# A graph layer on one core: edge places read from the running sum, two-byte selection masks, statistics four tiles ahead, two buffers for transposed h, remainders on GpSimd

## The chip, the cores and the metric

The kernel runs on one core of a Trainium2 chip. The metric is device time in microseconds (us), lower is better. Engines are called by the profile's names: PE (TensorE), DVE (VectorE), ACT (ScalarE), POOL (GpSimd), SP (SyncE, which here only issues transfers).

## The reference

One message-passing layer over 3125 nodes (256 features) and 53125 edges (16 attributes), hidden width 512:

```
h        = relu(layernorm(x))
messages = relu([h[i], h[j], edge_attr] @ mW1 + mb1) @ mW2 + mb2      # i = src, j = dst of the call
agg      = segment_sum(messages, i)
out      = x + h + relu([h, agg] @ uW1 + ub1) @ uW2 + ub2
```

## The kernel before

**Tiling.** Nodes are cut into NT = 25 tiles of NP = 125. Edges are laid out as 125 partitions x EC = 425 columns and belong to one of 25 buckets, the node tile of their end point. The kernel first sorts the edges by bucket, writes sorted records to DRAM, and then works through 240 pairs of 128 records.

**Stage one (0 to about 182 us).** DVE works out where each edge goes. `hot` is a 25 x 425 map per partition (one row a bucket, 1 where the edge is in it), made by five `compare` calls. `count` runs a running sum over it (`run`). From the sums at the end of every GC = 15 columns (a group; NG = 29 groups) come the counts per bucket and group, `cells_b`, which PE sums over partitions. DVE turns the totals into starts, adds offsets to `run`, multiplies by `hot` and sums over the 25 rows (`positions`, in five slices), which gives each edge's place; then it works out the DRAM rows (`block_row`). Meanwhile SP zeroes the record area in ten parts (`zero_part`, 1584 KB each), one ahead of each node tile's transfers, and the first FRONT = 14 node tiles are computed: `statistics` and `scales` on DVE (called from `slot`, placed by hand among the ordering work), `std` and `normalise` on ACT, transposes of h on PE, a copy of the transposed h out of PSUM on ACT, then three products (B, U, A) on PE and their copies on ACT. B and U go to DRAM from one buffer each (`B_sb`, `U_sb`), so a copy waits for the store of the tile before it. POOL adds x and h, and subtracts for the low part of A.

**Stage two (about 182 to 470 us).** For each of 29 groups DVE builds 15 selection masks (`onehot`) and `masked`, PE multiplies them (60 products a group), ACT copies the two sorted banks, DVE finishes the row number (`finish_stage`), POOL scatters four blocks to DRAM by indirect transfers. After every second group up to group 21 one more node tile (14 to 24) is computed. Edge attributes are split into three two-byte pieces: `piece1` and `piece2` on ACT, the subtractions between them (`rest1`, and the one ahead of `e3_set`) on DVE. Three buffers hold them.

**Stage three and four** are the pair loop and the output. The change touches neither.

Every engine runs its own list in order; a wait holds all that stands behind it on that engine.

## Time and profile before

| | us |
|---|---|
| median of 3 runs (lowest, highest) | 1387.89 (1382.67, 1390.19) |
| the profiled execution: its time | 1387.84 |
| its span | 1385.8 |
| PE busy | 1242.4 (90%) |
| DVE busy | 1143.2 (82%) |
| ACT busy | 766.5 (55%) |
| POOL busy | 692.4 (50%) |

The shares are averages over stages with different limits, so the stages are read one by one. The profile's time lies 2.0 us above its span.

### The profile page before, as it was taken

What the parts mean: (1) busy time and instruction counts of PE and PEld (TensorE: products, weight loads), DVE (VectorE), ACT (ScalarE), POOL (GpSimd) and SP (SyncE); (2) the same over time, 40 slices, a digit from 0 to 9 for tenths busy, and PEclk for the clock granted to TensorE, in tenths of its full rate; (3) what the DMA queues carried; (4) which work ended last, traced back from release to release, by engine and by line L of the source; (5) the groups of instructions that cost most, each with busy time, mean ns of one, the idle gap of its engine ahead of it and who ended that gap; (6) DMA issues with size and microseconds to landing.
All of it is one profiled execution on the core that took longest, in us unless ns stands there. A gap on an engine that the chain in (4) does not pass through costs nothing.

```text
span 1385.8 us, 30019 instructions
## 1 busy us (share of the span) xinstructions
PE 1242.4 (90%) x6789; PEld 816.6 (59%) x6879; DVE 1143.2 (82%) x2205; ACT 766.5 (55%) x2101; POOL 692.4 (50%) x658
## 2 busy tenths in 40 slices
PE   4776779888888499999999999999999999979998
PEld 2443357667668355555555555555555555459998
DVE  4769997888888399999999999999999999844444
ACT  1323324444444477777777777777777777633332
POOL 1222225666666766666666666666666666500000
PEclk9797889999999799999999999999999999989999
DMA  6764213323322366676666766776666667866400
GB/s 204 253 228 153 80 50 105 111 88 105 103 85 93 102 196 190 195 191 186 197 193 190 193 191 194 191 192 191 191 192 190 194 185 192 168 165 171 126 22 26
DMA packets 122055, 217.29 MB, mean 157 GB/s; under 512 B 20125, under 2 KB 74772, under 8 KB 122010
## 3 DMA queue, kind: packets, MB, share of 16 engines
q0 software_dynamic: 43872, 141.28, 36.0%
q1 hardware_dynamic: 67462, 58.40, 14.8%
q10 hardware_dynamic: 10676, 17.05, 4.0%
q8 instruction: 24, 0.39, 0.1%
q14 instruction: 21, 0.17, 0.0%
HBM read 164.63 MB, written 51.89 MB: 156 GB/s over the span
## 4 chain that ended last, share of the span: by engine, by line
PE 66%; DMA 13%; DVE 10%; issue 5%; ACT 3%; DVEq 2%; POOL 1%; SPq 1%; another core or an unknown queue 0%; ACTq 0%; POOLq 0%
PE ps L1111 12%; PE ps L1121 11%; PE ps L1068 10%; DMA rec<-records 9%; PE ps L1179 7%; PE ps L1113 5%; DVE mid L956 4%; PE ps L1046 4%; PE ps L1124 3%; PE ps L1170 3%; PE ps L1125 3%; PE ps L1052 2%; DMA U_dram<-selb 2%; PE ps L1056 2%; PE ps L1100 2%
## 5 line engine op out<-in xcount | busy, mean ns | idle before, releaser
L485 POOL DMA_INDIRECT mid<-B_dram,rec x480 | 476.6, 993 | 269.0 <-issue 129.3
L1111 PE MATMUL ps<-A,selT 125*128 x960 | 407.4, 505 | 6.0 <-DVE mid L956 3.9
L956 DVE TENSOR_TENSOR mid<-ps,mid 128x512 f32<-128x512 f32 x480 | 322.5, 688 | 26.6 <-issue 10.1
L1111 PEld LDWEIGHTS ps<-A,selT 125*128 125x128 f32 x960 | 175.3, 190 | 167.5 <-issue 155.2
L1121 PE MATMUL ps<-hid,sel 128*125 128x512 f32 x480 | 257.9, 619 | 0.0
L618 ACT ACTIVATE hid<-mid 128x512 f32<-128x512 f32 x240 | 151.8, 633 | 166.0 <-DVE mid L956 166.0
L471 POOL DMA_INDIRECT records<-mid,block_row x114 | 153.5, 1347 | 116.6 <-DVE mid L888 88.2
L895 DVE TENSOR_SCALAR S<-iotaq,S 125x512 bf16<-125x512 f16 (+1 forms) x425 | 150.8, 425 | 35.8 <-PE ps L1068 35.7
L1068 PE MATMUL ps<-tiles,S 125*128 125x208 bf16 x1690 | 156.6, 255 | 13.0 <-DVE tiles L907 7.2
L963 DVE SCALAR_TENSOR_TENSOR hid_lo<-mid,hid_hi 128x512 fp32r<-128x512 f32 x240 | 164.3, 685 | 0.6 <-ACT hid_hi L620 0.4
L948 DVE TENSOR_TENSOR S<-S,ps 125x512 f32 x240 | 162.6, 678 | 1.9 <-PE ps L1125 1.9
L620 ACT ACTIVATE hid_hi<-mid 128x512 fp32r<-128x512 f32 x240 | 151.4, 631 | 20.3 <-DVE mid L956 9.9
L1068 PEld LDWEIGHTS ps<-tiles,S 125*128 125x128 bf16 x1690 | 151.8, 99 | 17.6 <-issue 16.7
L1113 PE MATMUL ps<-w_edge,eT 128*128 128x512 bf16 x391 | 153.4, 392 | 0.0
L1046 PE MATMUL ps<-w_in,hid 128*125 128x512 f32 x100 | 76.0, 903 | 72.1 <-ACT hid L525 72.1
L1124 PE MATMUL ps<-hid_hi,sel 128*125 128x512 f32 x240 | 135.8, 566 | 4.1 <-DVE hid_lo L963 3.9
L937 DVE TENSOR_TENSOR selb<-iotab,rec 128x256 bf16<-128x256 bf16 x240 | 101.8, 424 | 39.5 <-DMA rec<-records 32.7
L1113 PEld LDWEIGHTS ps<-w_edge,eT 128*128 128x128 bf16 x480 | 46.8, 98 | 129.7 <-issue 129.7
L607 ACT CAST selT<-ps 128x256 fp32r<-128x256 f32 x240 | 89.4, 373 | 30.2 <-PE ps L1102 15.9
L616 ACT CAST sel<-selb 128x256 fp32r<-128x256 bf16 x240 | 102.9, 429 | 0.0
L1179 PEld LDWEIGHTS ps<-mid,w_in 128*128 128x128 f32 x800 | 95.0, 195 | 3.3 <-ACT mid L632 2.0
L1179 PE MATMUL ps<-mid,w_in 128*128 128x125 f32 x800 | 95.5, 278 | 1.4 <-ACT mid L632 1.4
(180 smaller groups left out, 1634.4 us busy)
## 6 DMA issues: line engine op xcount, KB each, us to landing
records<-S SPq DMA_DIRECT2D x10, 1584.0 KB, 13.7
rec<-records SPq DMA_DIRECT2D x240, 66.0 KB
mid<-B_dram,rec POOLq DMA_INDIRECT x480
B_dram<-rec ACTq DMA_DIRECT2D x25, 250.0 KB
U_dram<-selb ACTq DMA_DIRECT2D x25, 250.0 KB
late<-U_dram SPq DMA_DIRECT2D x25, 250.0 KB
mid<-in_edge_attr_dram SPq DMA_DIRECT2D x28, 117.2 KB
late<-xh_dram SPq DMA_DIRECT2D x25, 125.0 KB
```

Source lines behind the costliest of these rows:

```text
L471: gp.indirect_dma_start(records[:, :], bass.IndirectOffsetOnAxis(ap=block_row[:, s, k:k + 1], axis=0), staged[:, s % 2, k, :], None).then_ ...
L485: nc.gpsimd.indirect_dma_start(g[:, s, u, :], None, B_dram[:, :], bass.IndirectOffsetOnAxis(ap=rec_i[:, s, u, 0:1], axis=0)).then_inc(gath ...
L618: a.activation(hid[:, s % 2, :], g[:, s, 0, :], ACT.Relu).then_inc(hid_set, 1)
L948: v.tensor_tensor(row, row, S_ps[s % 2], ALU.add).then_inc(S_added, 1)
L956: v.tensor_tensor(g[:, s, u, :], z_ps[:, u, :], g[:, s, u, :], ALU.add).then_inc(z_summed, 1)
L963: v.scalar_tensor_tensor(hid_lo[:, s % 2, :], g[:, s, 1, :], 0.0, hid_hi[:, s % 2, :].bitcast(f32), ALU.max, ALU.subtract).then_inc(lo_set, 1)
L1068: last = mm(o, onehot[:, r, i, k * 128:(k + 1) * 128], masked[:, r, i, :], start=i == 0, stop=i == c - 1)
L1111: mm(z_ps[:, u, :], selT[0:NP, b, u, :], A[:, ds(k, 1), n, :].rearrange("p t h -> p (t h)"), start=n == 0, stop=False)
L1113: mm(z_ps[:, u, :], eT[:, b, u, :], w_edge[:, :], start=False, stop=True).then_inc(z_done, 1)
L1121: mm(S_ps[b], sel[:, b, 0, 0:NP].bitcast(f32), hid[:, b, :], start=True, stop=False)
L1124: mm(S_ps[b], sel[:, b, 1, 0:NP], hid_hi[:, b, :], start=False, stop=False)
L1179: last = mm(ps[:, 3, c * NP:(c + 1) * NP], w_upd[:, k, c * 128:(c + 1) * 128], ST[:, k, 0:NP], start=k == 0, stop=k == KH - 1)
```

## The change

It makes `hot` with 25 two-byte scalar compares instead of five broad four-byte ones, and gets the counts per cell by summing `hot` directly, ahead of any running sum. The offsets are worked out before the running sum and added into the first column of each group, so that the running sum yields the place itself; `positions` goes, and one multiplication and a tree of additions over the 25 rows take its place. `statistics` runs four tiles ahead (eight buffers of `stat`) and `normalise` two. The transposed h has two buffers, and PE transposes tile t + 1 ahead of the products of tile t. The two subtractions on edge attributes (`rest1`, and `piece3`) move from DVE to POOL, and ACT makes `piece2` and `piece1` between the two banks.

```diff
-        stat = sb("stat", [128, 4, 11])
+        stat = sb("stat", [128, 8, 11])
...
+        bucket_h = q_f.bitcast(f16)[:, 0:EC]
...
+        hT_more = eT[:, :, :, :].rearrange("p b u n -> p (b u n)").bitcast(f32).rearrange("p (k n) -> p k n", n=128)
-        hT = carve(128, KD * 128).rearrange("p (k n) -> p k n", n=128)
+        hT = [carve(128, KD * 128).rearrange("p (k n) -> p k n", n=128), hT_more[:, :, :]]
...
-                      ("hot_t", [NP, NT * EC + 1], bf16)),
+                      ("hot_t", [NP, NT * EC + 1], f16)),
...
+            def rest1(s):
+                c = group_cols(s)
+                pool.wait_ge(e1_set, s + 1)
+                e = ea[:, s % 3, 0:c, :]
+                gp.tensor_tensor(e, e, compact[:, s % 3, 0:c, 0:DE], ALU.subtract).then_inc(r1_set, 1)
+
+            def piece3(s):
+                c = group_cols(s)
+                pool.wait_ge(e2_set, s + 1)
+                pool.wait_ge(r1_set, s + 1)
+                e, three = ea[:, s % 3, 0:c, :], compact[:, s % 3, 0:c, :]
+                gp.tensor_tensor(three[:, :, 2 * DE:3 * DE], e, three[:, :, DE:2 * DE], ALU.subtract).then_inc(e3_set, 1)
+
             for t in range(FRONT):
                 node_part(t)
                 if t >= 1:
                     low_A(t - 1)
+                if t == 1:
+                    for i in range(3):
+                        rest1(i)
+                if t == 5:
+                    piece3(0)
+                    piece3(1)
...
+                if s + 2 < NG:
+                    piece3(s + 2)
+                if s + 3 < NG:
+                    rest1(s + 3)
...
+            def copy_hT(t):
+                act.wait_ge(hT_done, t + 1)
+                wait(act, A_done, t - 1)
+                a.copy(hT[t % 2][:, :, 0:NP], ps[:, 0, 0:KD * 128].rearrange("p (k n) -> p k n", n=128)[:, :, 0:NP]
+                       ).then_inc(hT_set, 1)
 
             def node_part(t):
+                if t + 4 < NT:
+                    std(t + 4)
                 if t + 2 < NT:
-                    std(t + 2)
+                    normalise(t + 2)
                 if t + 1 < NT:
-                    normalise(t + 1)
-                act.wait_ge(hT_done, t + 1)
-                wait(act, A_done, t)
-                a.copy(hT[:, :, 0:NP], ps[:, 0, 0:KD * 128].rearrange("p (k n) -> p k n", n=128)[:, :, 0:NP]
-                       ).then_inc(hT_set, 1)
...
+            std(2)
+            std(3)
             piece1(0)
             piece1(1)
             piece1(2)
             for b in range(2):
                 act.wait_ge(upd_stored[b], 16 * (KH // 2))
+            normalise(1)
+            copy_hT(0)
             for t in range(FRONT):
                 if t == 4:
                     piece2(0)
                     piece2(1)
                 node_part(t)
             for s in range(NG):
-                for b in range(banks(s)):
-                    stage_bank(s, b)
+                stage_bank(s, 0)
+                if s + 2 < NG:
+                    piece2(s + 2)
                 if s + 3 < NG:
                     piece1(s + 3)
-                if s + 2 < NG:
-                    piece2(s + 2)
+                if banks(s) > 1:
+                    stage_bank(s, 1)
                 if tile_after(s) is not None:
...
             def slot(t):
-                if t + 1 < NT:
-                    scales(t + 1)
                 if t + 2 < NT:
-                    statistics(t + 2)
-
-            def rest1(s):
-                c = group_cols(s)
-                dve.wait_ge(e1_set, s + 1)
-                e = ea[:, s % 3, 0:c, :]
-                v.tensor_tensor(e, e, compact[:, s % 3, 0:c, 0:DE], ALU.subtract).then_inc(r1_set, 1)
+                    scales(t + 2)
+                if t + 4 < NT:
+                    statistics(t + 4)
...
-            def compare(k):
-                rows = slice(AC * k, AC * (k + 1))
-                v.tensor_tensor(hot[:, rows, :], bucket.rearrange("p (o c) -> p o c", o=1).to_broadcast([NP, AC, EC]),
-                                cols0[0:NP, rows].rearrange("p (a o) -> p a o", o=1).to_broadcast([NP, AC, EC]),
-                                ALU.is_equal).then_inc(buckets_set, 1)
...
-            slot(0)
-            compare(1)
-            compare(2)
-            rest1(0)
-            slot(1)
-            compare(3)
...
-            for k in range(NA):
-                v.tensor_copy(upto_v[:, k, :, 0:NG - 1], runs[:, k, :, GC - 1:GC * (NG - 1):GC])
...
+            link(v.tensor_copy(bucket_h, bucket))
...
+            for a in range(NT):
+                last = v.tensor_scalar(hot[:, a, :], bucket_h, float(a), None, ALU.is_equal)
+            link(last)
+            cells_ag = blocks[0:NP, :].rearrange("p (a g) -> p a g", g=NG)
+            v.tensor_reduce(cells_ag[:, :, 0:NG - 1], hot[:, :, 0:GC * (NG - 1)].rearrange("p a (g c) -> p a g c", c=GC),
+                            AX.X, ALU.add)
+            link(v.tensor_reduce(cells_ag[:, :, NG - 1:NG],
+                                 hot[:, :, GC * (NG - 1):EC].rearrange("p a (o c) -> p a o c", o=1), AX.X, ALU.add))
+            v.tensor_copy(cells_b, blocks[0:NP, :]).then_inc(cells_set, 1)
             scales(0)
+            statistics(2)
...
+            scales(1)
+            statistics(3)
...
+            slot(0)
+            dve.wait_ge(upd_done, KH)
...
+            v.memset(upto[:, :, 0], 0.0)
+            link(v.tensor_tensor(upto[:, :, 1:], offset.rearrange("p (k m) -> p k m", k=NA),
+                                 cells_b.rearrange("p (k m) -> p k m", k=NA), ALU.add))
+            link(v.tensor_tensor(offset.rearrange("p (k m) -> p k m", k=NA), offset.rearrange("p (k m) -> p k m", k=NA),
+                                 upto[:, :, 0:AC * NG], ALU.subtract))
+            hot_first = hot[:, :, 0:GC * (NG - 1) + 1:GC]
+            link(v.tensor_tensor(hot_first, hot_first, off_ag, ALU.add))
+            for k in range(NA):
+                part = slice(AC * k * EC, AC * (k + 1) * EC)
+                link(v.tensor_tensor_scan(run_t[:, part], hot_t[:, part], hot_t[:, part], 0.0, ALU.add, ALU.max))
+                slot(k + 1)
+            link(v.tensor_tensor(hot_first, hot_first, off_ag, ALU.subtract))
+            flat = slice(0, NT * EC)
+            link(v.tensor_tensor(run_t[:, flat], run_t[:, flat], hot_t[:, flat], ALU.mult))
+            slot(6)
+            for n in (12, 6, 3):
+                link(v.tensor_tensor(run[:, 0:n, :], run[:, 0:n, :], run[:, n:2 * n, :], ALU.add))
             slot(7)
+            v.tensor_tensor(run[:, 0, :], run[:, 0, :], run[:, 1, :], ALU.add)
+            link(v.tensor_tensor(run[:, 2, :], run[:, 2, :], run[:, NT - 1, :], ALU.add))
+            link(v.tensor_tensor(pos_f, run[:, 0, :], run[:, 2, :], ALU.add))
...
-            def positions(g0, g1):
-                c0, c1 = g0 * GC, min(g1 * GC, EC)
-                full = min(g1, NG - 1)
-                cf = full * GC
-                part = run[:, :, c0:cf].rearrange("p a (g c) -> p a g c", c=GC)
-                    last = v.tensor_tensor(
-                        part[:, rows], part[:, rows],
-                        off_ag[:, rows, g0:full].rearrange("p a (g o) -> p a g o", o=1).to_broadcast(
-                            [NP, NA, full - g0, GC]), ALU.add)
...
-                link(v.tensor_tensor(run[:, :, c], run[:, :, c], hot[:, :, c], ALU.mult))
-                v.tensor_reduce(pos_f[:, c], run[:, :, c].rearrange("p a c -> p c a"), AX.X, ALU.add)
...
-            slot(13)
+            slot(10)
+            slot(11)
...
+            slot(12)
+            slot(13)
...
-                if 1 <= s and s + 1 < NG:
-                    rest1(s + 1)
-                dve.wait_ge(e2_set, s + 1)
-                e, three = ea[:, s % 3, 0:c, :], compact[:, s % 3, 0:c, :]
                 link(v.tensor_copy(compact_i[:, s % 3, 0:c, 24:26], meta_i[:, GC * s:GC * s + c, :]))
-                v.tensor_tensor(three[:, :, 2 * DE:3 * DE], e, three[:, :, DE:2 * DE], ALU.subtract).then_inc(e3_set, 1)
                 dve.wait_ge(e3_set, s + 1)
...
+            def transpose_h(t):
                 pe.wait_ge(h_set, t + 1)
                 wait(pe, hT_set, t)
                 for k in range(KD):
                     last = nc.tensor.transpose(ps[:, 0, k * 128:k * 128 + NP], h_t[t % 2][:, k * 128:(k + 1) * 128],
                                                ident[0:NP, 0:NP])
                 last.then_inc(hT_done, 1)
+
+            def node_part(t):
+                if t + 1 < NT:
+                    transpose_h(t + 1)
                 pe.wait_ge(hT_set, t + 1)
                 wait(pe, B_set, t)
                 for k in range(KD):
-                    last = mm(ps[0:NP, 1, :], hT[:, k, 0:NP], w_dst[:, k, :], start=k == 0, stop=k == KD - 1)
+                    last = mm(ps[0:NP, 1, :], hT[t % 2][:, k, 0:NP], w_dst[:, k, :], start=k == 0, stop=k == KD - 1)
...
-            node_part(0)
-            for t in range(1, 6):
-                node_part(t)
...
-            for t in range(6, FRONT):
+            transpose_h(0)
+            for t in range(FRONT):```

Two places of the order in which the engines take their instructions. First DVE near its start, ahead of the first `scales` (the reciprocal on `stat`); `hot_t` is the map, `S` holds the edge lists. Before:

```order
L725 CAST S<-S 125x425
L729 TENSOR_TENSOR hot_t<-S,mid 125x2125
L684 RECIPROCAL stat<-stat 125x1
L685 SCALAR_TENSOR_TENSOR stat<-stat 125x1
L741 CAST S<-S 17x512
```

After:

```order
L752 CAST S<-S 125x425
L753 CAST S<-S 125x425
L756 TENSOR_SCALAR hot_t<-S 125x425 x25
L759 TENSOR_REDUCE S<-hot_t 125x25x28
L761 TENSOR_REDUCE S<-hot_t 125x25
L763 CAST mid<-S 125x725
L717 RECIPROCAL stat<-stat 125x1
L718 SCALAR_TENSOR_TENSOR stat<-stat 125x1
L709 BN_STATS stat<-S 125x6
L711 BN_AGGR stat<-stat 125x2
L767 CAST S<-S 17x512
```

All 25 masks and the sums over them now stand ahead of the first scale, where one block of five did; the splitting of the edge weights (`17x512`) comes after.

Then POOL, around the scatters of two groups (`records<-mid,block_row`) with a node tile between them. Before:

```order
L471 DMA records<-mid,block_row 30208x264 x8
L445 TENSOR_TENSOR S<-S,hid 125x256
L450 TENSOR_TENSOR A<-A 125x512
L471 DMA records<-mid,block_row 30208x264 x8
L445 TENSOR_TENSOR hid<-hid 125x256
```

After:

```order
L446 TENSOR_TENSOR S<-S,hid 125x256
L451 TENSOR_TENSOR A<-A 125x512
L464 TENSOR_TENSOR mid<-mid 125x15x16
L457 TENSOR_TENSOR mid<-mid 125x240
L495 DMA records<-mid,block_row 30208x264 x4
L464 TENSOR_TENSOR mid<-mid 125x15x16
L457 TENSOR_TENSOR mid<-mid 125x240
L495 DMA records<-mid,block_row 30208x264 x4
```

Two subtractions of 240 elements a partition now stand ahead of each group's four scatters.

## Rows read from the trace of the kernel before

**Rows 1.** Busy time by stretch: stretch, length, busy us of PE, PEld, DVE, ACT, POOL, clock, DMA share, GB/s.

```profile
37.00:182.00 145.00, 107.20 (x381) 59.97 (x381) 124.73 (x157) 44.46 (x97) 29.64 (x26) 0.83 0.50 169
182.00:458.00 276.00, 235.28 (x1987) 196.92 (x1987) 231.20 (x604) 120.78 (x406) 170.74 (x131) 0.93 0.28 93
```

**Rows 2.** Timeline of ACT in stage one: start, duration, instruction [idle before <-what ended it].

```profile
16.62 1.05 ACT L568 COPY tiles<-ps 128x512 f32<-128x512 f32 x2
...
35.85 0.29 ACT L508 ACTIVATE stat<-stat,epsc 125x1 f32<-125x1 f32 x1 [5.47 <-issue]
...
50.39 0.59 ACT L529 COPY rec<-ps 125x512 f32<-125x512 f32 x1 [3.62 <-DMA B_dram<-rec]
...
115.34 0.59 ACT L529 COPY rec<-ps 125x512 f32<-125x512 f32 x1 [7.20 <-DMA B_dram<-rec]
...
176.66 0.59 ACT L529 COPY rec<-ps 125x512 f32<-125x512 f32 x1 [3.30 <-PE ps L1046]
```

**Rows 3.** Timeline of PE in stage one.

```profile
18.62 9.70 PE L1028 MATMUL ps<-tiles 128*128 128x512 f32 x16
...
56.43 1.98 PE L1046 MATMUL ps<-w_in,hid 128*125 128x512 f32 x4 [1.74 <-ACT hid L525]
...
62.20 0.43 PE L1040 MATMUL ps<-ident,hid 125*128 125x125 f32 x2
...
188.27 12.21 PE L1068 MATMUL ps<-tiles,S 125*128 125x208 bf16 x120 [7.15 <-DVE tiles L907]
```

**Rows 4.** Timeline of SP's transfer issues.

```profile
21.23 5.04 SPq L357 DMA_DIRECT2D w_edge<-S  x8
...
110.22 1.12 SPq L375 DMA_DIRECT2D records<-S  x1
```

**Rows 5.** Timeline of DVE in stage one.

```profile
13.43 2.40 DVE L729 TENSOR_TENSOR hot_t<-S,mid 125x2125 bf16<-125x2125 f32 x1
...
18.02 0.68 DVE L744 TENSOR_TENSOR S<-S 17x512 bf16<-17x512 f32 x1
...
113.89 1.34 DVE L839 TENSOR_TENSOR run_t<-run_t,hot_t 125x2250 f16<-125x2250 f16 x1
115.27 4.95 DVE L840 TENSOR_REDUCE S<-run_t 125x90 f32<-125x2250 f16 x1
...
171.72 0.94 DVE L874 TENSOR_REDUCE mid<-S 128x29 f32<-128x754 f32 x1
```

**Rows 6.** Timeline of PE in stage two.

```profile
286.47 3.62 PE L1046 MATMUL ps<-w_in,hid 128*125 128x512 f32 x4 [2.67 <-ACT hid L525]
...
307.70 3.38 PE L1046 MATMUL ps<-w_in,hid 128*125 128x512 f32 x4 [2.67 <-ACT hid L525]
...
416.70 10.87 PE L1068 MATMUL ps<-tiles,S 125*128 125x208 bf16 x120
```

**Rows 7.** Timeline of DVE, two groups and a tile of stage two.

```profile
285.62 3.39 DVE L895 TENSOR_SCALAR S<-iotaq,S 125x512 bf16<-125x512 f16 x4
...
289.03 3.36 DVE L895 TENSOR_SCALAR S<-iotaq,S 125x512 bf16<-125x512 f16 x11
292.31 0.40 DVE L698 TENSOR_TENSOR mid<-mid 125x240 f32<-125x240 f32 x1
...
292.84 0.41 DVE L905 TENSOR_TENSOR mid<-mid 125x240 bf16<-125x240 f32 x1
...
299.50 1.14 DVE L895 TENSOR_SCALAR S<-iotaq,S 125x512 bf16<-125x512 f16 x4 [3.61 <-PE ps L1068]
```

**Rows 8.** Timeline of POOL in the same stretch.

```profile
286.56 0.81 POOL L445 TENSOR_TENSOR S<-S,hid 125x256 f32<-125x256 f32 x1
287.34 1.25 POOL L450 TENSOR_TENSOR A<-A 125x512 fp32r<-125x512 f32 x1
```

**Rows 9.** Timeline of DVE in the last groups, without node tiles.

```profile
437.01 1.34 DVE L895 TENSOR_SCALAR S<-iotaq,S 125x512 bf16<-125x512 f16 x4
...
444.37 1.27 DVE L895 TENSOR_SCALAR S<-iotaq,S 125x512 bf16<-125x512 f16 x4
```

More of the change, by code:

```diff
@@ L507, in std @@
                 act.wait_ge(var_set, t + 1)
-                a.activation(stat[0:NP, t % 4, 8:9], stat[0:NP, t % 4, 7:8], ACT.Sqrt, bias=epsc[0:NP, :]
+                a.activation(stat[0:NP, t % 8, 8:9], stat[0:NP, t % 8, 7:8], ACT.Sqrt, bias=epsc[0:NP, :]
                              ).then_inc(std_set, 1)
@@ L821, in _ @@
             v.tensor_scalar(ended, pair_iota, ends_diag[:, 0:1], None, ALU.is_ge).then_inc(ended_set, 1)
-            def positions(g0, g1):
-                c0, c1 = g0 * GC, min(g1 * GC, EC)
-                full = min(g1, NG - 1)
-                cf = full * GC
-                part = run[:, :, c0:cf].rearrange("p a (g c) -> p a g c", c=GC)
-                for lo in range(0, NT, NA):
-                    rows = slice(lo, lo + NA)
-                    last = v.tensor_tensor(
-                        part[:, rows], part[:, rows],
-                        off_ag[:, rows, g0:full].rearrange("p a (g o) -> p a g o", o=1).to_broadcast(
-                            [NP, NA, full - g0, GC]), ALU.add)
-                if g1 == NG:
-                    last = v.tensor_tensor(run[:, :, cf:EC], run[:, :, cf:EC],
-                                           off_ag[:, :, NG - 1:NG].to_broadcast([NP, NT, EC - cf]), ALU.add)
-                link(last)
-                c = slice(c0, c1)
-                link(v.tensor_tensor(run[:, :, c], run[:, :, c], hot[:, :, c], ALU.mult))
-                v.tensor_reduce(pos_f[:, c], run[:, :, c].rearrange("p a c -> p c a"), AX.X, ALU.add)
+            slot(8)
             upto_pair = blocks[0:NPAIR // 2, 0:2 * (NT + 1)].rearrange("p (h a) -> p h a", h=2)
@@ L848, in _ @@
             link(v.tensor_tensor(bucket_hot[:, :, :], upto_pair[:, :, 1:], upto_pair[:, :, 0:NT], ALU.subtract))
-            positions(0, 6)
-            slot(8)
-            positions(6, 12)
             slot(9)
-            positions(12, 18)
-            slot(10)
-            positions(18, 24)
-            slot(11)
-            positions(24, NG)
-            slot(12)
-            link(v.tensor_scalar(q_f, pos_f, 1.0 / BLK, -0.375, ALU.mult, ALU.add))
+            link(v.tensor_scalar(q_f, pos_f, 1.0 / BLK, -1.0 / BLK - 0.375, ALU.mult, ALU.add))
             link(v.tensor_scalar_add(q_f, q_f, ROUND))
@@ L864, in _ @@
             for k in range(BLK):
-                last = v.tensor_scalar(mask[:, :, k], pos_f, float(k), -1.0, ALU.is_equal, ALU.mult)
+                last = v.tensor_scalar(mask[:, :, k], pos_f, float(k + 1), -1.0, ALU.is_equal, ALU.mult)
             last.then_inc(places_done, 1)
             dve.wait_ge(places_done, 1)
-            slot(13)
+            slot(10)
+            slot(11)
             link(v.tensor_tensor(delta[:, :, 1:NT + 1], place_ga, starts[:, :, 0:NT], ALU.subtract))
@@ L1051, in node_part @@
                     for k in range(KD):
-                        last = mm(o, w_node[:, k, c * 128:(c + 1) * 128], hT[:, k, 0:NP], start=k == 0, stop=k == KD - 1)
+                        last = mm(o, w_node[:, k, c * 128:(c + 1) * 128], hT[t % 2][:, k, 0:NP], start=k == 0, stop=k == KD - 1)
                 last.then_inc(U_done, 1)
@@ L1055, in node_part @@
                 for k in range(KD):
-                    mm(ps[0:NP, 2, :], hT[:, k, 0:NP], w_src[:, k, :], start=k == 0, stop=False)
+                    mm(ps[0:NP, 2, :], hT[t % 2][:, k, 0:NP], w_src[:, k, :], start=k == 0, stop=False)
                 mm(ps[0:NP, 2, :], onesb[0:3, 0:NP], bias3[:, :], start=False, stop=True).then_inc(A_done, 1)
@@ L1080, in _ @@
             mm(ps[0:NP, 7, 0:C0], before, cells_b[:, 0:C0], start=True, stop=True).then_inc(cells_summed, 1)
-            for t in range(6, FRONT):
+            transpose_h(0)
+            for t in range(FRONT):
                 node_part(t)
```

42 lines of the change are left out of this document (7 added, 35 removed).

## Prediction

> **What bounds the kernel now.** I read the busy time by stretch first, then the timelines of the engines in the two stages that the change touches. In 37 to 182 us PE is busy 107 of 145 us and DVE 125; in 182 to 458 us PE 235 of 276 and DVE 231 [rows 1]. No engine is full in either, so the waits decide.
>
> Stage one ends when PE has done its 14th node tile and DVE has then built the masks of group 0: PE waits 7.15 us for those and starts at 188.27 [rows 3]. The tile loop had two paces. Up to tile 7 ACT's copy of B waited for the store of the tile before: the copies of tiles 1 and 7 start at 50.39 and 115.34 behind a DMA, six tiles in 65.0 us, 10.8 each [rows 2]. Those are the tiles that share the DMA engines with the zeroing, whose last part is issued at 110.22 [rows 4]. From tile 7 to 13 the copies go from 115.34 to 176.66, 10.2 us each, and the last one follows PE [rows 2]; the timeline shows each tile waiting there for a `slot` between DVE's `positions`. PE itself needs 6.2 us for a tile's products and the next transposes when nothing holds it, from 56.43 to the end of the piece at 62.20 [rows 3].
>
> Stage two, up to group 21, is a cycle of two groups and one tile: PE's B products start at 286.47 and 307.70. The mean is (416.70 - 188.27) / 11 = 20.8 us a cycle, and in each PE idles 2.67 us for the copy of the transposed h, while two groups cost it 10.87 us [rows 3, 6]. DVE also idles 3.6 us a cycle, for PE [rows 7]. After group 21 there are no tiles, and DVE's groups follow each other at 7.36 us (437.01 to 444.37), so there DVE and POOL set the pace, not PE [rows 9].
>
> **The change, part by part: the start.** All 25 masks and their sum come ahead of the first scale. A mask of 425 two-byte elements: four of 512 took 1.14 us, 0.285 each, so 0.24 if it scales [rows 7]; four-byte ones took 2.40 for 2125, 0.48 for 425 [rows 5]. Every second row starts on an odd half word, so I take 0.34, 8.5 us in all, between 6.0 and 12. The sum over 10625 elements: 754 contiguous ones took 0.94 us, which gives 13.2 with whatever is fixed in it; 2250 strided ones took 4.95, which would give 23 [rows 5]. The elements lie contiguous, so I take 11.5; half of that is the low end. With two casts, about 1.2, the first scale comes at 13.43 + 1.2 + 8.5 + 11.5 = 34.6 instead of 13.43 + 2.40 = 15.8: **19 us later**.
>
> Who stands behind it: ACT's `normalise(0)`, and behind that in ACT's list the copies to `tiles`, at 16.62 now [rows 2], for which PE's 9.70 us block at 18.62 waits [rows 3]. All of it moves by 19, and so does ACT's 5.47 us wait for the stores of the update weights, ended at 35.85 [rows 2]. The edge weights are split after that (done at 18.70 now [rows 5]), so SP issues the eight placements at about 38 instead of 21.23 [rows 4]; that hides behind the PE block. PE then sums the cells at about 48, the scans let DVE reach `slot(0)` at about 58, and the copy of B of tile 0, 4.9 us behind the 35.85 row now, comes at about 59.7 instead of 40.8.
>
> **The change: the node tiles.** With statistics four ahead, `normalise` two ahead and two buffers, nothing but the B and U stores holds a tile. While zeroing goes on I keep nearly the old pace: 7 tiles at 10.5 us, tile 7 at 133. The last zeroing part now goes out one tile earlier, because SP's wait is for h, which is two tiles ahead. Tiles 8 to 13 then go at PE's own 6.2, with hand-overs 6.5: tile 13 at 133 + 39 = 172. PE finishes it 4.4 us later (as 181.1 stands to 176.66 now [rows 2, 3]), 176.5 instead of 181.1 (188.27 less the wait of 7.15). DVE must be done by then: it loses `positions` (five slices of which the multiplication is 1.34 and the sum 4.95 [rows 5]) and gains one multiplication of 10625 at the same rate (6.3) and about 9000 additions (5.3). Of its 124.7 us in the stretch [rows 1] some 88 are left, from 48 to 136, stretched by the slots that wait for ACT to about 158: cover of 18 us. Group 0's masks still come after PE's last product of the stage. **Stage one: -4.6, and -0.4 for the subtraction gone from group 0, together -5.**
>
> **The change: stage two.** PE's floor falls to 10.87 + 6.2 = 17.1 a cycle. But DVE and POOL come close. DVE's cycle is 21.2 - 3.6 = 17.6 us of work and stalls [rows 6, 7]; the two subtractions, 0.40 and 0.41 us [rows 7], leave it twice: -1.6, so 16.0. They become four on POOL. POOL took 0.81 for 256 elements and 1.25 for 512 [rows 8], so about 0.7 for 240 (bounds 0.41, DVE's own time, and 1.5, twice the row, since two-byte inputs with strides appear in no POOL row). **They also stop DVE**: POOL's two operations at 286.56 to 288.59 lie inside DVE's block of four masks that took 3.39 us, where the same four took 1.14 at 299.50 [rows 7, 8]: 2.25 us lost for 2.03 of POOL. The new ones stand at the same place, right behind the scatters. So DVE's cycle is 16.0 + 4 x 0.7 = 18.8 us, above PE's 17.1: **11 cycles x (18.8 - 20.8) = -22**. In the tail, for five groups, 7.36 - 0.8 + 1.4 = 8.0 each: **+3**. The reordering of ACT's pieces between the banks costs nothing: ACT is busy 121 of 276 us there [rows 1].
>
> The Trainium skill's page "SBUF — State Buffer" (Who interferes with whom) says VectorE and GpSimd take turns on a shared pair of ports, each locking out the other for a whole instruction. The trace agrees with it, by the 3.39 against 1.14 us above. By its rule the moved work would bring DVE nothing, and the gain would be that of the bubble on PE alone, which the sum already has.
>
> **The sum.** -5 - 22 + 3 = -24 us. The profiled execution took 1387.8, practically the median of the runs, so the forecast is **1364 us**. The pair loop and the output keep their length.
>
> **The rivals.**
>
> *Late setup.* The start slips by 19 us, and the pace under zeroing stays 10.8 for eight tiles: tile 7 at 135 and up to one more slow tile give a stage that ends at 185 to 190. For it: the stores and not DVE held those tiles. Against it: one part fewer is left behind each tile. Stage one +5 instead of -5: 1374 us. Chance 0.15.
>
> *Free setup.* The stores were slow because a zeroing part went out with each; if the parts go early, tiles run at 8 us from the start, and stage one ends near 165. That is -16 instead of -5; with remainders of 0.5 us stage two gives 11 more: 1342 us. Chance 0.13.
>
> *The order on POOL binds.* `piece3` waits for ACT's cast of that group behind the first bank, and stands ahead of the scatters. If the hand-over costs 1.5 us a cycle more, a cycle takes 20.3: -5.5 for the 11, +3 and -5: 1380 us. Against it: ACT is idle most of that time. Chance 0.13.
>
> *Slower.* With v us for one remainder on POOL the change is -5 + 11 x (16.0 + 4v - 20.8) + 5 x (2v - 0.8) = 54v - 62 us. It turns at v = 1.15, and is slower by more than 0.5% from 1.3. At 1.5 it gives +19: 1407 us. For it: no POOL row has mixed types and strides. Against it: POOL's two rows go by the number of elements. The page "Perfetto Trace Analysis" of the Trainium skill warns that moving work from the DVE to GPSIMD might not help, since they share a port; no run here yet shows this move. Chance 0.08.
>
> **The numbers.** The forecast (1352 to 1371) has 0.51. Within 0.5%, some 7 us, is about what a measurement of this kernel can't tell from no change; it and above are reached by the worse ends of the hand-over and late cases and by the last: faster 0.87, same 0.05, slower 0.08. The range, from close to the free setup to the hand-over case and a little above, is 1345 to 1383.
>
> **What would show it.** Right: the first `scales` at 34 to 35 us; PE's 9.70 us block near 37; the B copy of tile 0 near 60, tiles 0 to 6 about 10.5 apart with DMA as the releaser and later ones about 6.5 with PE; group 0's products near 183; cycles of 18.8 us, no 2.67 us wait for the copy of h; POOL's remainders at 0.7 us, with DVE's mask blocks longer by as much; the last groups at 8.0. Wrong: masks and their sum at their high ends (12 and 23 us), a tile loop that stays at 10 us after the zeroing, or a cycle that stays above 20 because POOL's list is full.

## The result and the profile after

| | before | after |
|---|---|---|
| median (lowest, highest), 4 runs each | 1389.04 (1382.67, 1393.40) | 1351.05 (1348.67, 1352.19) |
| ratio, with its 95% interval | | 0.9728 (0.9687 to 0.9769) |
| span of the profiled execution | 1385.8 | 1346.7 |

The change takes 38 us off; 24 were forecast, and 1351 lies in the range. From the start of group 0's products (186.04) to that of group 22 (376.57), the kernel after needs 190.5 us where the one before needed 228.4 [rows 3, 6]. The other stages moved by 2.2 us or less:

| us from the span's start | before | after | moved | forecast |
|---|---|---|---|---|
| PE starts group 0 | 188.27 | 186.04 | -2.2 | -5 |
| from there to group 22 (11 cycles) | 228.43 | 190.53 | -37.9 | -22 |
| from there to the first pair | 58.41 | 60.14 | +1.7 | +3 |
| pair loop and output | 910.7 | 910.0 | -0.7 | 0 |

Busy time by stretch after, with the columns of [rows 1]. In stage two PE is busy 221 of 245 us and DVE 235, at a granted clock of 0.97 instead of 0.93:

```profile
37.00:180.00 143.00, 107.25 (x395) 60.63 (x393) 90.89 (x123) 49.11 (x111) 61.20 (x31) 0.84 0.59 196
180.00:425.00 245.00, 221.05 (x1985) 190.20 (x1985) 235.22 (x546) 123.99 (x416) 192.16 (x186) 0.97 0.33 105
```

Stage one, DVE's timeline after. The masks, their sum, the first scale; then the two strided operations on the first column of each group, the first scan, the one multiplication, and the wait for x with the row arithmetic that starts behind it:

```profile
13.79 4.62 DVE L756 TENSOR_SCALAR hot_t<-S 125x425 f16<-125x425 f16 x25
18.44 11.09 DVE L759 TENSOR_REDUCE S<-hot_t 125x700 f32<-125x10500 f16 x1
...
30.21 0.15 DVE L717 RECIPROCAL stat<-stat 125x1 f32<-125x1 f32 x1
...
53.15 0.92 DVE L807 TENSOR_TENSOR tiles<-tiles 125x725 f32<-125x725 f32 x1
54.10 3.29 DVE L810 TENSOR_TENSOR hot_t<-hot_t,tiles 125x725 f16<-125x725 f16 x1
57.42 4.59 DVE L813 TENSOR_TENSOR_SCAN run_t<-hot_t 125x2125 f16<-125x2125 f16 x1
...
100.13 6.19 DVE L817 TENSOR_TENSOR run_t<-run_t,hot_t 125x10625 f16<-125x10625 f16 x1
...
154.67 0.43 DVE L709 BATCH_NORM_STATS2 stat<-S 125x6 f32<-125x256 f32 x1 [6.84 <-DMA S<-in_x_dram]
...
155.23 1.45 DVE L862 TENSOR_TENSOR S<-tiles,S 128x725 f32<-128x725 f32 x1
...
168.48 0.16 DVE L717 RECIPROCAL stat<-stat 125x1 f32<-125x1 f32 x1
```

ACT's timeline of the same stage, which answers [rows 2]: the copies of B of tiles 0, 6, 9, 11, 12 and 13. Nine intervals from 53.09 to 145.50 are 10.3 us on average, and tile 12 comes 12.7 us behind tile 11, since its `normalise` (169.63) waits for the scale at 168.48:

```profile
53.09 0.58 ACT L557 COPY rec<-ps 125x512 f32<-125x512 f32 x1 [1.30 <-PE ps L1038]
...
114.52 0.58 ACT L557 COPY rec<-ps 125x512 f32<-125x512 f32 x1 [2.85 <-DMA B_dram<-rec]
...
145.50 0.58 ACT L557 COPY rec<-ps 125x512 f32<-125x512 f32 x1 [6.58 <-DMA B_dram<-rec]
...
157.68 0.59 ACT L557 COPY rec<-ps 125x512 f32<-125x512 f32 x1 [0.82 <-DMA B_dram<-rec]
...
169.63 0.58 ACT L539 ACTIVATE hid<-S,stat 125x256 f32<-125x256 f32 x1
170.37 0.58 ACT L557 COPY rec<-ps 125x512 f32<-125x512 f32 x1
...
177.12 0.59 ACT L557 COPY rec<-ps 125x512 f32<-125x512 f32 x1 [2.76 <-DMA B_dram<-rec]
```

SP's timeline, to set beside [rows 4]: the third and the fourth zeroing part, 23 us apart, and the last, 18.7 us later than before:

```profile
51.25 1.19 SPq L376 DMA_DIRECT2D records<-S  x1
...
74.46 0.39 SPq L376 DMA_DIRECT2D records<-S  x1
...
128.89 1.03 SPq L376 DMA_DIRECT2D records<-S  x1
```

PE's timeline in both stages, to set beside [rows 3, 6]. The four B products stand right behind the transposes, with no wait for the copy of h; two groups and a tile take 17.38 us (290.17 to 307.55):

```profile
32.21 8.93 PE L1017 MATMUL ps<-tiles 128*128 128x512 f32 x16 [13.90 <-ACT tiles L596]
...
290.17 5.52 PE L1060 MATMUL ps<-tiles,S 125*128 125x208 bf16 x60
296.32 5.51 PE L1060 MATMUL ps<-tiles,S 125*128 125x208 bf16 x60 [0.63 <-issue]
301.67 0.38 PE L1028 MATMUL ps<-ident,hid 125*128 125x125 f32 x2
301.88 1.88 PE L1038 MATMUL ps<-w_in,hid 128*125 128x512 f32 x4
...
307.55 5.53 PE L1060 MATMUL ps<-tiles,S 125*128 125x208 bf16 x60
```

The bubble cost more than its 2.67 us. In eight of the eleven cycles before, the four B products behind it took 2.45 to 3.64 us, and after they take 1.88 or 1.90 in every cycle; with the 16 products behind them that is 1.3 us a cycle on average, beside 2.6 us of waiting. In the rows below (busy time by stretch again, first before, then after) the granted clock of the B products is 0.53, close to the lower level of 1.2 GHz, right behind 2.67 us in which PE did nothing [rows 6]; after, with no wait ahead of them, it is 1.00, the level of 2.4 GHz:

```profile
286.47:290.09 3.62, 3.62 (x5) 1.53 (x6) 3.62 (x9) 0.00 (x0) 2.80 (x4) 0.53 0.26 80
```

```profile
301.90:303.80 1.90, 1.90 (x8) 0.93 (x7) 1.87 (x4) 1.43 (x6) 1.59 (x2) 1.00 0.39 142
```

DVE and POOL in one such cycle, which answer [rows 7, 8]. DVE has no wait in it. It builds masks in two blocks a group, of four and of eleven. Its blocks of four masks take 3.79 and 1.90 us, where the same four took 1.14 undisturbed [rows 7], and the small operation behind the first takes 0.64 us instead of 0.18. First DVE, then POOL, whose last two scatters of a group stand at the top:

```profile
286.68 3.79 DVE L889 TENSOR_SCALAR S<-iotaq,S 125x512 bf16<-125x512 f16 x4
290.39 0.64 DVE L882 SCALAR_TENSOR_TENSOR mid<-mid 128x16 int32<-128x16 f32 x1
290.95 3.36 DVE L889 TENSOR_SCALAR S<-iotaq,S 125x512 bf16<-125x512 f16 x11
...
296.95 1.90 DVE L889 TENSOR_SCALAR S<-iotaq,S 125x512 bf16<-125x512 f16 x4
298.78 0.18 DVE L882 SCALAR_TENSOR_TENSOR mid<-mid 128x16 int32<-128x16 f32 x1
```

```profile
284.53 0.96 POOL L495 DMA_INDIRECT records<-mid,block_row  x1 [0.30 <-issue]
285.79 1.81 POOL L495 DMA_INDIRECT records<-mid,block_row  x1 [0.30 <-issue]
287.62 0.81 POOL L446 TENSOR_TENSOR S<-S,hid 125x256 f32<-125x256 f32 x1
288.40 1.25 POOL L451 TENSOR_TENSOR A<-A 125x512 fp32r<-125x512 f32 x1
289.62 0.69 POOL L464 TENSOR_TENSOR mid<-mid 125x240 bf16<-125x240 f32 x1
290.28 0.69 POOL L457 TENSOR_TENSOR mid<-mid 125x240 f32<-125x240 f32 x1
...
297.08 0.70 POOL L464 TENSOR_TENSOR mid<-mid 125x240 bf16<-125x240 f32 x1
297.75 0.69 POOL L457 TENSOR_TENSOR mid<-mid 125x240 f32<-125x240 f32 x1
```

### The profile page after: what moved, and what is told of

It is laid out like the page before. It is cut to its first block, busy times and chain, and to the rows that moved or that the text cites. A ratio compares the mean times of both kernels' runs of the same rounds, so it can differ in the third digit from the quotient of the medians.

```text
span 1346.7 us, 30065 instructions
## 1 busy us (share of the span) xinstructions
PE 1221.1 (91%) x6789; PEld 809.1 (60%) x6879; DVE 1122.0 (83%) x2138; ACT 765.6 (57%) x2101; POOL 740.4 (55%) x716
## 4 chain that ended last, share of the span: by engine, by line
PE 49%; DVE 23%; DMA 16%; issue 5%; POOL 3%; DVEq 2%; ACT 1%; SPq 0%; another core or an unknown queue 0%; ACTq 0%; POOLq 0%
PE ps L1101 12%; DVE S L889 12%; PE ps L1111 10%; DMA rec<-records 10%; PE ps L1169 7%; PE ps L1103 5%; DVE mid L945 4%; PE ps L1114 3%; PE ps L1160 3%; DMA xh_dram<-S 3%; DVE tiles L896 3%; PE ps L1115 2%; PE ps L1090 2%; DVEq L930 1%; PE ps L1092 1%
## 5 line engine op out<-in xcount | busy, mean ns | idle before, releaser
L1060 PE MATMUL ps<-tiles,S 125*128 125x208 bf16 x1690 | 158.3, 256 | 18.8 <-issue 12.2
L889 DVE TENSOR_SCALAR S<-iotaq,S 125x512 bf16<-125x512 f16 (+1 forms) x425 | 170.2, 470 | 0.7 <-PE ps L1060 0.7
L1060 PEld LDWEIGHTS ps<-tiles,S 125*128 125x128 bf16 x1690 | 151.7, 99 | 25.3 <-issue 24.4
L653 ACT ACTIVATE hid_hi<-mid 128x512 fp32r<-128x512 f32 x240 | 151.4, 631 | 22.1 <-DVE mid L945 10.3
L495 POOL DMA_INDIRECT records<-mid,block_row x114 | 135.1, 1185 | 42.8 <-issue 28.1
L1115 PE MATMUL ps<-hid_lo,sel 128*125 128x512 f32 x240 | 94.9, 396 | 0.0
## 6 DMA issues: line engine op xcount, KB each, us to landing
records<-S SPq DMA_DIRECT2D x10, 1584.0 KB, 13.5
```

The lines of the kernel that those rows point to most:

```text
L889: last = v.tensor_scalar(onehot[:, r, k, 0:128 * SETS[s]], iotaq[0:NP, 0:128 * SETS[s]], q_f[:, GC * s + k:GC * s + k + 1], None, ALU.is_e ...
L1060: last = mm(o, onehot[:, r, i, k * 128:(k + 1) * 128], masked[:, r, i, :], start=i == 0, stop=i == c - 1)
```

## The experiments

Every kernel starts from the changed one and was timed beside the kernel before on its own chip. The pair loop and output take 914 to 919 us there instead of 910, so kernels of different batches are compared by their ratio to before, and within a span by its parts.

| kernel | median us | ratio to before (95%) | group 0 | group 22 | first pair |
|---|---|---|---|---|---|
| changed kernel, result | 1351.05 | 0.9728 (0.9687, 0.9769) | 186.04 | 376.57 | 436.71 |
| changed kernel, again | 1356.77 | 0.9745 (0.9708, 0.9781) | 187.39 | 377.97 | 437.90 |
| transposes back | 1397.69 | 1.0039 (1.0017, 1.0061) | 194.22 | 419.17 | 477.83 |
| subtractions on DVE | 1348.66 | 0.9672 (0.9628, 0.9717) | 184.06 | 371.52 | 429.04 |
| the same again | 1346.91 | 0.9673 (0.9637, 0.9709) | 183.62 | 369.76 | 427.32 |
| `piece3` twice | 1376.46 | 0.9872 (0.9843, 0.9900) | 189.29 | 390.26 | 455.91 |
| `rest1` first | 1351.49 | 0.9697 (0.9672, 0.9722) | 178.09 | 369.81 | 429.85 |
| rows spread | 1352.25 | 0.9701 (0.9664, 0.9738) | 181.82 | 372.13 | 432.15 |
| early scales | 1342.12 | 0.9645 (0.9603, 0.9687) | 172.07 | 362.44 | 422.48 |
| zeroing in pairs | 1351.88 | 0.9700 (0.9659, 0.9740) | 179.27 | 370.01 | 429.95 |
| three edits | 1331.51 | 0.9558 (0.9523, 0.9593) | 168.04 | 355.05 | 412.57 |
| three edits and pairs | 1337.95 | 0.9582 (0.9556, 0.9607) | 171.86 | 359.12 | 416.76 |
| three edits, 14 parts | 1324.92 | 0.9535 (0.9496, 0.9574) | 167.19 | 354.51 | 412.04 |

**Transposes back.** The transposes of tile t, `normalise` and the copy of h stand again directly ahead of that tile's products; the two buffers and everything else stay. PE's part of the edit:

```
 def node_part(t):                 # PE
-    if t + 1 < NT:
-        transpose_h(t + 1)
+    if t > 0:
+        transpose_h(t)
```

> The changed kernel with PE's transposes of tile t back behind the products of tile t - 1, and ACT's normalise one tile ahead and its copy of the transposed h in the old place; both buffers stay. Theory A (stage two was bound by PE's wait for the copy of h): the cycle goes from 17.4 back to about 20.5 us, with a wait of some 2.7 us ahead of PE's B products in each, and the time rises by about 34 us. Theory B (DVE's share was the bound): the cycle rises by less than 1.5 us and the time by less than 16.

The gain is gone, and the rest of the change alone is a little slower than before. In every tile PE waits again for the copy of h, 2.09 us in the two shown, which are 20.6 us apart (20.5 on average); DVE waits about 3.7 us a cycle. Group 0 starts 6.0 us later than in the kernel before, so with the old order of the transposes the rest of the change costs time in stage one. PE's timeline:

```profile
290.96 2.60 PE L1038 MATMUL ps<-w_in,hid 128*125 128x512 f32 x4 [2.09 <-ACT hid L545]
311.56 2.72 PE L1038 MATMUL ps<-w_in,eT 128*125 128x512 f32 x4 [2.09 <-ACT eT L545]
```

**Subtractions on DVE.** `rest1` and `piece3` go back to DVE's list, behind the masks, and ACT makes its pieces behind both banks.

```
-                if s + 2 < NG:
-                    piece3(s + 2)          # POOL's list, and rest1(s + 3)
...
+                    rest1(s + 1)           # DVE's list, behind the masks of group s
...
+                v.tensor_tensor(three[:, :, 2 * DE:3 * DE], e, three[:, :, DE:2 * DE], ALU.subtract)
```

> The changed kernel with the two subtractions on edge attributes back on DVE, and ACT's two pieces back behind both banks. Theory A (the subtractions gain DVE nothing, since each one on POOL stops DVE's masks for most of its length): DVE's cycle is the changed one, 17.4 us, less the 1.6 us or so of extra stall, plus 1.6 for the two subtractions twice: 17.2 to 17.6; the last groups 7.4 instead of 7.6 us; the whole time within 4 us of the changed kernel's. Theory B (the move is what freed DVE): the cycle goes to 18.5 to 19 us and the time up by 13 to 18 us.

At 1348.66 it seemed to gain nothing against the 1351.05 of the result, but that was on another chip. So the changed kernel and this one were run side by side:

> The changed kernel itself once more, beside the next three, since the pair loop and the output of the earlier batch took 916 to 919 us where the changed kernel's profile had 910. Theory A (a difference of the batch, not of the kernels): here too it takes 916 to 919 us, the ratio to before stays near 0.973, and the first pair stays at 436 to 438 us. Theory B (the experiments made the pair loop longer): 910 again.

> Both subtractions back on DVE, as in the first experiment, now beside the changed kernel. Theory A (the operations on POOL cost DVE's masks a stall each, and their order on POOL costs a little too): 4 to 8 us faster than the changed kernel, first pair at 429 instead of 436.7, DVE's cycle 17.0 instead of 17.4, last groups 7.1 apart instead of 7.6. Theory B (noise between batches): within 2 us of it.

On one chip the changed kernel takes 1356.77 us and the one with both subtractions on DVE 1346.91: **that part of the change, the two subtractions with ACT's order of the pieces, costs 10 us.** The parts of the span add up: group 0 at 183.62 instead of 187.39 (-3.8), the 11 cycles 186.1 instead of 190.6 (-4.4), the first pair another 2.4 sooner, with the last groups 7.1 us apart instead of 7.6. In the cycles both PE (0.07 us idle in each) and DVE (0.02) are full in this kernel.

**`piece3` twice.** To have the price by itself, POOL issues the second subtraction of every group two times, with the same result.

```
+                gp.tensor_tensor(three[:, :, 2 * DE:3 * DE], e, ..., ALU.subtract).then_inc(twice_set, 1)
+                pool.wait_ge(twice_set, s + 1)
                 gp.tensor_tensor(three[:, :, 2 * DE:3 * DE], e, ..., ALU.subtract).then_inc(e3_set, 1)
```

> The second subtraction of each group is issued twice on POOL, with the same result: two more operations of 0.69 us in a cycle, one in a group without tile. Theory A (the forecast's step: a subtraction on POOL stops DVE for its full length): the cycle rises by 1.4 us from 17.3 to 18.7, which is 15 us for eleven, the last groups from 7.6 to 8.3, in all 19 us more, 1375 us, 0.987 of before. Theory B (DVE loses only about half of it, as 2.8 us were forecast and about 1.6 paid): the cycle rises by 0.8, in all 11 us more. Theory C (the stall is hidden): within 3 us.

The ratio rose to theory A's 0.987, some 18 to 20 us more than the changed kernel, but not by its mechanism. The cycle rose by 0.94 us (17.38 to 18.32 in the cycles shown, 17.33 to 18.27 on average) for two operations of 0.65 us or a little more: 0.5 each, near theory B's 0.4. PE's timeline:

```profile
299.44 5.52 PE L1063 MATMUL ps<-tiles,S 125*128 125x208 bf16 x60
306.52 5.51 PE L1063 MATMUL ps<-tiles,S 125*128 125x208 bf16 x60 [1.57 <-DVE tiles L899]
...
317.76 5.52 PE L1063 MATMUL ps<-tiles,S 125*128 125x208 bf16 x60
```

The eleven cycles are 10.4 us longer; 1.9 came in stage one, and 5.7 from group 22 to the first pair, more than either theory had. The 0.94 isn't all a stall of DVE. POOL's list is nearly full in this kernel (it waits 0.3 us a cycle for other engines, in the changed kernel 1.1), and behind the first cycle DVE waits 3.0 us in all for ACT, where in the changed kernel it waits for nothing. At the end POOL issues its last scatter at 450.80 us instead of 432.88, and 2.3 of the 5.7 us come behind PE's last group.

The pair of kernels above gives the price from the other side. DVE's timeline with both subtractions on it:

```profile
313.31 0.40 DVE L721 TENSOR_TENSOR mid<-mid 125x240 f32<-125x240 f32 x1
313.63 0.40 DVE L896 TENSOR_TENSOR mid<-mid 125x240 bf16<-125x240 f32 x1
313.95 0.17 DVE L897 COPY mid<-S 125x30 int32<-125x30 int32 x1
```

From start to start the two take 0.64 us, not 0.80, so four put 1.3 us on DVE. The cycle falls by 0.4, so on POOL the four had cost DVE 1.7, or 0.4 each.

**`rest1` first.** The three subtractions of stage one stay on POOL, but ahead of its first addition of x and h.

```
+            for i in range(3):
+                rest1(i)
             for t in range(FRONT):
                 node_part(t)
-                if t == 1:
-                    for i in range(3):
-                        rest1(i)
```

> The first three subtractions of stage one stay on POOL but stand ahead of its addition of x and h of tile 0 instead of behind that of tile 1. In the changed kernel they run from 63.83 to 69.98 us beside DVE's scans of 4.6 us, and the additions of tiles 2 and 3 end at 74.9 and 81.1, on which SP's next zeroing part and x load wait. Theory A (what the remainders cost in stage one is that they hold these additions behind DVE's scans): the fourth zeroing part goes out near 65 instead of 75, group 0's products start near 184 instead of 187.4, and the rest is unchanged: time 3 to 4 us less, 0.972 of before. Theory B (what they cost there is something else, the later ones or ACT's order): group 0 stays at 187.

Group 0 starts 8 to 9.3 us sooner than in the two profiles of the changed kernel, more than twice what was expected, and the ratio is lower by 0.003 to 0.005, inside the intervals. POOL's timeline of the changed kernel shows where the time went; operations that fall beside DVE's scans (4.59 us) are about as long as those or longer, whatever their size:

```profile
58.09 4.97 POOL L451 TENSOR_TENSOR A<-A 125x512 fp32r<-125x512 f32 x1 [7.95 <-ACT A L569]
63.03 6.14 POOL L457 TENSOR_TENSOR mid<-mid 125x240 f32<-125x240 f32 x3
69.14 4.99 POOL L446 TENSOR_TENSOR S<-S,hid 125x256 f32<-125x256 f32 x1
```

With `rest1` first, POOL's timeline has the three at 43.89, where DVE's operations are short, and tile 2's addition ends at 64.9 instead of 74.1:

```profile
43.89 2.20 POOL L457 TENSOR_TENSOR mid<-mid 125x240 f32<-125x240 f32 x3 [39.94 <-ACT mid L522]
...
59.88 4.99 POOL L446 TENSOR_TENSOR S<-S,hid 125x256 f32<-125x256 f32 x1
```

SP stores x + h of a tile only behind that addition (`xh_set`), and behind the store stand the next zeroing part and the next x. The fourth part goes out at 65.20 instead of 74.46, the last at 122.41 instead of 128.89. In the kernel with both subtractions on DVE the fourth part goes out as early (65.53), but group 0 starts only 3.8 us sooner; what takes the rest back there isn't known.

**Rows spread.** The row arithmetic is taken apart and put ahead of the slots 9, 10 and 11.

```
+            row_block(0)
+            row_block(1)
             slot(9)
...
+            row_block(2)
             slot(10)
+            row_block(3)
             slot(11)
-            for k in range(4):   # the row arithmetic, between slots 11 and 12
```

> The changed kernel with the 13 us of row arithmetic on DVE spread over the places where it waits for x (before slots 9, 10 and 11), in place of one block between slots 11 and 12. Theory A (this block holds ACT's tile 12 for 7.6 us): that wait goes, and PE's products of group 0 start 5 to 7 us earlier than 186.0; the time falls by 5 to 7 us. Rival (the stores and the zeroing set the pace, so a tile gained is lost at the next store): less than 2 us.

Tile 12 isn't held: the copies of B of tiles 10 to 13 start at 153.04, 159.30, 165.24 and 171.18, 6.0 apart. Group 0 starts 4 to 5.6 us sooner, and the ratio is lower by 0.003 to 0.004, inside the intervals; the timelines are the evidence here.

**Early scales.** `scales(0)` and `scales(1)` go ahead of the masks, and two statistics and the split of the edge weights between the masks and their sum.

```
             statistics(1)
+            scales(0)
+            scales(1)
             dve.wait_ge(ids_loaded, 32)
```

> The changed kernel with scales of tiles 0 and 1, and the split of the edge weights, ahead of the sum over the masks. PE's block of weight products starts near 17 instead of 32 us, the cells are summed near 34 instead of 43 us, and tile 0's B copy comes near 43 instead of 53. Theory A (a late start is paid in full): group 0's products start 8 to 10 us earlier, and the time falls as much. Rival (the zeroing is spread one part a tile and sets its own length, or DVE's block ahead of tile 12 does): less than 3 us.

Group 0 starts at 172.07, 14 to 15 us sooner where 8 to 10 were expected. The first scale comes at 8.85 us, 21.4 sooner and ahead of its place in the kernel before (15.74), and tile 0's copy of B at 43.94, 9 to 10 sooner; where the other 4 to 5 us of group 0 come from wasn't followed up. The slow tiles stay: the copies of B of tiles 2 to 9 go from 62.24 to 133.35 at 10.2 us.

**Zeroing in pairs.** Two parts ahead of each of the tiles 0 to 4.

```
-                if t < ZPARTS:
-                    zero_part(t)
+                if 2 * t < ZPARTS:
+                    zero_part(2 * t)
+                    zero_part(2 * t + 1)
```

> Two zeroing parts ahead of each of the first five tiles' transfers instead of one ahead of ten. In the changed kernel the DMA engines are busy only 0.37 of 60 to 80 us, since the fourth part waits for the fourth h until 74.5. Theory A (zeroing is a fixed amount of transfer, 15.8 MB, and the tiles are slow until it is over): the last part is issued near 82 instead of 129 and has landed by 110; the tiles after that follow at 6.2 us, about three slow tiles fewer, 4 us each: tile 13 some 8 to 12 us earlier, time 10 us less if DVE keeps up (its row arithmetic holds tile 12, so perhaps 6). Theory B (two parts in flight delay each store of B twice as much): the first five tiles go at 14 us or more, and the time does not fall, perhaps 5 us more.

Both theories were half right: the copies of B of tiles 3 to 6 (87.17 to 125.89) were 10.6 to 14.6 us apart, those from tile 6 to 13 (172.71) 6.7. The last parts were issued at 87.74, and group 0 started 8.1 us sooner. It fills a lull: the changed kernel's DMA engines are busy 0.37 of the time from 60 to 80 us, and 0.91 and 0.82 of it before and behind, and with pairs they are busy 0.88 of it. The median is only 4.9 us lower on the same chip, and the intervals of the ratios overlap. Busy time by stretch in the changed kernel:

```profile
41.00:60.00 19.00, 12.14 (x51) 7.13 (x51) 16.29 (x18) 6.12 (x16) 3.39 (x2) 0.82 0.91 316
60.00:80.00 20.00, 13.82 (x49) 7.34 (x49) 19.64 (x17) 6.64 (x15) 20.00 (x7) 0.83 0.37 130
80.00:100.00 20.00, 16.14 (x70) 10.06 (x70) 10.07 (x9) 7.78 (x18) 8.67 (x6) 0.91 0.82 249
```

**Three edits.** Early scales, rows spread and both subtractions on DVE, in one kernel.

> First scales and the split of the weights ahead of the masks' sum, row arithmetic spread over three slots, and both subtractions back on DVE, all in one. Theory A (the three act on different waits, so they add): stage one -14 and -4, stages after it -5: first pair at 414 to 418, time 20 to 23 us less than the changed kernel, 0.957 of before. Theory B (the row arithmetic is hidden again once the tiles start early, as the last slow tiles then end later than DVE): first pair near 419, 17 us less.

1331.51 us, 25.3 less than the changed kernel on the same chip, and the first pair 25.3 sooner: 19.4 in stage one, 3.6 in the cycles, 2.4 behind them. They nearly add, as theory A says: by themselves the three gave 22 to 25 us in stage one, and together 19.4.

Two variants of it, first with the pairs:

> The three edits of the kernel with early scales, spread row arithmetic and both subtractions on DVE, and with them two zeroing parts ahead of each of the first five tiles. Theory A (these waits are separate): first pair near 405 to 408 instead of 412.6, 1325 us, 0.951 of before. Theory B (the zeroing starts early enough there and its length is set by the transfers, with the DMA engines busy most of that time): within 3 us of 1331, 0.956.

Theory B, or a little worse: group 0 at 171.86, 3.8 later than without pairs, with intervals that overlap. Then with 14 smaller parts (`ZPARTS = 14`):

> The kernel of the three edits (early scales, spread row arithmetic, subtractions on DVE) with the zeroing cut into 14 parts of 1131 KB, one ahead of each of the 14 tiles, instead of ten of 1584 KB. There ten tiles went at about 10.3 us and the last four at 5 to 7. Theory A (a slow tile is limited by volume: 0.77 MB of its own and 1.58 MB of zeroing in 10.3 us is 228 GB/s, so 0.77 and 1.13 MB take 8.3 us): tile 13's copy of B comes some 11 us sooner, less what DVE or the x loads then hold: 1321 to 1327 us, 0.950 of before. Theory B (a store waits about as long behind a part of either size): all 14 tiles go at 10 us, 14 to 16 us slower, 1346 us. Theory C (only the total of the zeroing counts, and the stage shifts by nothing): within 3 us of 1331.5.

Theory C: group 0 at 167.19 against 168.04. The tiles go at 8.8 us on average (43.74 to 158.25, 13 intervals, from 6.4 to 13.5 but for the last, 4.7) instead of nine intervals at 10.3 and four at 5.8, and the last copy of B comes only 1.3 us sooner. Its ratio, 0.9535, is the best, but its interval overlaps that of the three edits. So ten parts or 14 make no difference that can be told; pairs took 8.1 us off the start of group 0 in the changed kernel and cost 3.8 in this one. What would be had by zeroing elsewhere wasn't measured.

No kernel tests the new masks and the loss of `positions` by themselves, so what they gain on their own isn't shown.

## Why the prediction was right, and where it was wrong

The direction and its main step, the bubble on PE, were right. The size was off by 14 us, almost all of it in stage two. That stage one came within 3 us of its forecast is luck: errors of both signs cancelled.

- **Stage two, -22 forecast, -37.9 measured.** The mechanism was right: with the bubble gone DVE's list is full and sets the cycle, and without the transposes ahead nothing of the gain is left. The mis-sized term is `4 x 0.7`. POOL's operations did take 0.69 us, but DVE lost about 0.4 for each, 1.6 us a cycle instead of 2.8, and that is 13 of the 16 us. Three sources agree. With `piece3` twice the cycle grew by 0.47 for each, not all of it a stall. Between the two places of the subtractions the four cost 1.7. And in the cycle shown, beside four operations on POOL the four masks took 3.79 us, against 3.39 beside two [rows 7, 8], and the small one behind them 0.46 more, so 0.4 for each of the two added; the other two cost 0.76 (1.90 against 1.14). The forecast read its price from one block with two longer operations (2.25 us lost for 2.03); why the short ones behind them cost less than their length isn't shown. Another 2 us are a wait of DVE for ACT in the kernel before, 0.18 us a cycle (ahead of 300.82, for one), which the forecast counted as work. The cycle came to 17.3 us, not 18.8, and PE's share of it is nearly as long: PE idles 0.63 us in it.
- **Masks and sum.** 25 masks took 4.62 us (0.185 each) where 8.5 were forecast, with a low end of 6.0: the first took 0.31 us, start to end, and all others 0.26 to 0.27, on odd half words or not. The sum took 11.4 us against 11.5. So the first scale came at 30.21 instead of 34.6, +14.5 us, and tile 0's copy of B at 53.09 instead of 59.7. The two strided operations, 3.29 us each, have no price of their own in the forecast.
- **"7 tiles at 10.5, later ones at 6.5".** This step failed. It took nine intervals of 10.3 us; the last zeroing part went out 18.7 us later than before, not a tile earlier. The late start moved the whole stretch (early scales), and the 6.14 us of `rest1` on POOL, stretched by DVE's scans, held x + h, and so the parts and the loads of x (`rest1` first). The forecast had priced what POOL does to DVE and not what DVE does to POOL.
- **"Cover of 18 us" for DVE.** This failed too. DVE wasn't through at 158; since `statistics` runs four ahead, it waits for each x (6.84 us at 154.67), and the 13 us of row arithmetic behind that wait held tile 12.
- **The tail**: 7.63 us between groups instead of 8.0, and +1.7 instead of +3; the same mis-sized price, though it is nearer to the forecast here (by the forecast's own sum 0.54 us for each subtraction, and by the block of four masks, 2.42 us at 390.08 against 1.27 [rows 9], 0.58).
- **The rivals.** *Late setup* had its mechanism right, as early scales show. It didn't come to +5 since the start slipped by 14.5 us and not 19, nine tiles went at 10.3 and not eight at 10.8, and the tiles behind the zeroing at 5.6 to 6.8 but for the held one. *Free setup* didn't come: the stores stay slow while zeroing goes on. *The order on POOL binds* and *Slower* are refuted for stage two: only the first cycle, 18.2 us, was above 17.4, and v was 0.4 to 0.6 by what DVE lost. But moving the subtractions did cost 10 us, so the warning of the Trainium skill, "Perfetto Trace Analysis" (Optimizing Scalar/DVE Operations), that such a move to GPSIMD might not help, holds here as measured.

The Trainium skill, "SBUF — State Buffer" (Who interferes with whom), says that the shared ports are an exclusive lock, held for the whole instruction. On POOL's side the trace agrees: 4.97 and 4.99 us beside scans of 4.59. On DVE's side it holds only in part: by the rule the doubled subtraction would add 1.3 to 1.4 us a cycle, and it added 0.94.

## What to carry to other kernels

When work moves between two engines that stop each other, price both directions and the queue behind the engine that is stopped: here a short addition behind a 4.6 us scan held a DMA queue. Take such a price from two runs that differ in that operation alone, look whether the added operations have filled the other engine's list, and count on the engine that takes the work the time from start to start: one block overstated the price here (0.7 for 0.4), and the sum of the durations did too (0.80 for 0.64). A bubble on PE is worth more than its length where the products behind it run at the lower clock (2.6 us of waiting and 1.3 of slow products a cycle here). A gain from removing it lasts until the next engine's list is full, so moving work off the path onto that engine's partner gives part of it back. Setup work that is put ahead of the first release of a pipeline delays all of it, and two of these edits (scales first, arithmetic spread between the releases) let group 0 start 14 and 4 us sooner for a few moved lines.

## What the runs showed of the hardware that was not expected

- PE, four products of 512 columns: 1.88 us at a granted clock of 1.00, and up to 3.64 right behind 2.67 us in which PE did nothing; with the same wait ahead of them they took 1.98 us at 1.00 three times of eleven, so the wait alone doesn't decide it.
- DVE, two-byte scalar compare of 425 elements: 0.185 us from start to start, where the f16 compare of 512 took 0.285 [rows 7]. Sum over 10500 contiguous two-byte elements: 11.09 us, 1.06 ns each; over 2250 strided ones 4.95, 2.2 ns each [rows 5].
- DVE, 725 two-byte elements at a step of 15: 3.29 us; 725 contiguous four-byte ones in the same kernel 0.92.
- The fourth scatter of a group, issued beside DVE's two-input operation of 1.78 us, takes 1.81 us (2.56 in the kernel before, where it is issued with it), the three ahead of it 0.96 to 1.11. In both kernels it ends 0.8 us behind DVE's operation: 287.60 behind 286.76, and 286.53 behind 285.70.
- The same kernel's pair loop and output took 910.0 us on one chip and 916.8 on another, more than several of the edits are worth.
